# Rotary attention: two-bank row maxima, and 32-term row products of two heads on two row groups

## The chip, the cores and the metric

One Trainium2 chip, eight NeuronCores. Each batch of two is worked on by four cores: every core computes all 1,024 tokens of its batch through the middle stages, and a quarter of them in the last ones. The cores exchange nothing in the stage that the change touches. The time is that of the slowest core, in microseconds (us).

## The reference, cut to what matters

The network adds eight blocks to a residual stream `x` of shape (2, 1024, 128), each on a layer norm of `x`: a state-space block, a local-attention transformer, a causal attention, the same transformer again, the **rotary attention** of this case, a sign-weight linear layer, a multi-head attention and the linear layer again. The rotary attention is

```
q = _apply_rope(to_heads(x @ Wq.T + bq))      # 16 heads of 8 dimensions
k = _apply_rope(to_heads(x @ Wk.T + bk))
v = to_heads(x @ Wv.T + bv)
scores = einsum('bhsd,bhed->bhse', q, k) / sqrt(8)
attn = softmax(scores)                        # over all 1024 keys, no mask
out = einsum('bhse,bhed->bhsd', attn, v)
return out.reshape(b, l, 128) @ Wo.T + bo
```

The softmax subtracts a maximum before `exp`. Any number near the true row maximum serves, since it cancels in the division.

## The kernel before, in words

Every engine runs a program of its own and waits for the others on semaphores. The stage is the class `Rope`; its methods `sp`, `pool`, `pe`, `act` and `dve` are those programs, written out by hand. PSUM has eight banks of 128 x 512 float32, called `bank[0]` to `bank[7]`, or `ps[:, i, :]`.

**Operands.** q and k are split into three bfloat16 parts each. A head's product q.k is the sum over all nine pairs of parts, 9 x 8 = 72 terms, so `ra_qs` and `ra_ks` hold 72 partitions of terms. They are filled by reading a DRAM tensor `parts` again and again (the function `load`, on the queue SP): 8 transfers for each of four *units* (a unit is four heads), 1,152 KB for each unit. Partition 72 of `ra_qs` holds the negated row maxima, partition 72 of `ra_ks` holds ones, so that a 73-term product gives scores that already have the maximum taken off.

**Sections.** The work is cut into eight sections z: four units times two halves of the queries (512 each). For a section there are three kinds of work.

- *Row products and row maxima.* `row(r)` multiplies 128 queries of one head with 512 keys (72 terms) into one bank, and VectorE takes the maximum along the bank (`row` in `dve`). A section has 32 of these. `maxima` joins the two halves and negates, `turn_maxima` transposes the 128 x 16 result on TensorE, ScalarE copies it, and SP's queue writes it to partition 72 of `ra_qs` (four transfers, counted in `maxima_loaded`).
- *Scores and exponentials.* In each of eight steps j (128 keys), `scores` computes two heads into two banks for a pair, and ScalarE's `exps` takes `exp` of both banks in one instruction of 1,024 columns. Two pairs of banks alternate: banks 0, 1 and banks 2, 3.
- *Values.* `attend(z, j)` multiplies the four heads' exponentials of a step with the values, four products side by side on four column groups (32 columns each), accumulated in bank 6. A column of ones gives the denominators. `sums` spreads them, ScalarE takes `Ln` and `exp(-.)` of them (`inverse`), VectorE multiplies (`output`).

**Order.** The row products run ahead: when step (z, j) starts, `rows_before(z, j)` of them have been issued, a whole section and 12 more. Row results, the transposed maxima and the sums share a ring of three banks (`RING`: 4, 5, 7). TensorE's order of a step is: pair 0 of the scores, one row product, pair 1, one row product, `attend` of the step before, two row products. Before the loop the first 44 row products run, each with a dummy product of 256 columns behind it (`warm`), then four dummy products of 512 columns. The last eight outputs `output` (projection with `Wo`) come at step j = 6 of the last section (four) and behind the last `attend` (three, then `sums`, then one).

## Time and profile before

| | us |
|---|---|
| Median of 3 runs | 1189.53 (1137.28 to 1224.39) |
| The profiled execution | 1139.73 |
| Its span, slowest core (core 1) | 1138.0 |
| The rotary stage's first row product | at 705.65 |
| Its first scores | at 740.04 |
| Its last `attend` | at 932.92 |

The page's first part gives the busy time of each engine over the whole span. Parts that list instructions by line give the number of them, the busy time of all, the mean duration of one in ns, and the time for which the engine stood idle just before, with what ended that. In the timeline each row starts with its start time and its length, both in us. A row with x2 covers two instructions: its length reaches from the start of the first to the end of the last. Products on TensorE overlap, one starts before the former has ended, so the distance between two starts is shorter than a duration.

### The profile page before, as it was taken

To read this page: it belongs to the slowest core of one execution; us is meant where nothing else is said; L and a number is where in the kernel's file an instruction comes from. 1 tells how busy PE (TensorE), PEld (TensorE's weight loads), DVE (VectorE), ACT (ScalarE), POOL (GpSimd) and SP (SyncE) were. 2 spreads that over 40 slices of the span, in tenths; PEclk is the share of its full clock that TensorE was granted. 3 is DMA by queue.
4 is the path that set the end of the run, shared out by engine and by line. 5 is a ranking of instruction groups with operands and counts; after the bars stand their busy time and mean duration, and the time that the engine had idled before them with its cause. 6 is when DMAs were issued, how large, how long until landed. Compare 5 with 4: busy or idle time off the path is not lost. (4 is left out here: it accounts for less than half of the span.)

```text
span 1138.0 us, 14926 instructions; the slowest of 8 cores (1125.1 to 1138.0 us)
## 1 busy us (share of the span) xinstructions
PE 966.3 (85%) x5785; PEld 485.7 (43%) x5785; DVE 611.7 (54%) x901; ACT 544.0 (48%) x745; POOL 124.5 (11%) x101
## 2 busy tenths in 40 slices
PE   4669777799999767889999777999999985799996
PEld 2335442444444223344444333622222222488885
DVE  0576663565665232556565342988888605434241
ACT  2433214566656324656677321076666762345442
POOL 1045944000000130000000030000000005000000
PEclk8788977999999889899999888999999998799999
DMA  6200005132231000331323026500000002200000
GB/s 190 102 1 1 0 1 153 39 94 68 60 89 25 14 1 9 91 92 38 89 61 71 1 73 130 83 1 1 1 1 1 1 1 84 43 2 1 2 1 8
DMA packets 20888, 48.97 MB, mean 43 GB/s; under 512 B 5465, under 2 KB 12049, under 8 KB 19473
## 3 DMA queue, kind: packets, MB, share of 16 engines
q1 hardware_dynamic: 20818, 48.01, 17.4%
q8 instruction: 47, 0.77, 0.3%
q14 instruction: 23, 0.19, 0.1%
HBM read 21.46 MB, written 1.72 MB: 20 GB/s over the span
## 5 line engine op out<-in xcount | busy, mean ns | idle before, releaser
L2050 DVE TENSOR_REDUCE ra_mx<-ps 128x1 f32<-128x512 f32 x256 | 162.1, 686 | 47.3 <-PE ps L1893 47.3
L1995 ACT ACTIVATE ra_pt<-ps 128x1024 f32<-128x1024 f32 x128 | 123.7, 1022 | 42.9 <-PE ps L1910 42.8
L1893 PE MATMUL ps<-ra_ks,ra_qs 72*128 72x512 bf16 x256 | 90.7, 385 | 8.7 <-DMA ra_ks<-parts 7.9
L1910 PE MATMUL ps<-ra_qs,ra_ks 73*128 73x512 bf16 x256 | 75.6, 380 | 4.7 <-ACT ra_pt L1995 4.5
L891 PE MATMUL ps<-sq,headw 64*64 64x512 f32 x256 | 63.6, 615 | 9.3 <-ACT pt L1060 9.3
L882 PE MATMUL ps<-hA,wl 128*128 128x512 f32 x128 | 64.8, 629 | 6.7 <-DVE nT L203 6.4
L1138 DVE TENSOR_TENSOR ab<-ps,rot 128x1024 f32<-128x1024 f32 x32 | 39.2, 1225 | 57.1 <-ACT sq L1047 37.3
L1923 PE MATMUL ps<-ra_pt,ra_vc 128*32 128x512 f32 x512 | 68.2, 605 | 0.6 <-ACT ra_pt L1995 0.6
L1424 PE MATMUL ps<-cm_qm,cm_kk 128*128 128x32 f32 (+7 forms) x256 | 55.5, 327 | 4.0 <-DVE cm_bm L1653 4.0
L1146 DVE TENSOR_TENSOR ab<-xw,rot 128x1024 f32<-128x1024 f32 x32 | 39.2, 1224 | 36.2 <-DMA xw<-xs 36.1
L1060 ACT ACTIVATE pt<-ps 128x1024 f32<-128x1024 f32 x32 | 32.8, 1026 | 52.9 <-PE ps L904 52.9
L1053 ACT ACTIVATE ps<-ps,cols 128x1024 f32<-128x1024 f32 x32 | 34.8, 1088 | 45.9 <-PE ps L891 45.9
L1537 ACT ACTIVATE cm_pt<-ps 128x64 f32<-128x64 f32 (+3 forms) x64 | 26.2, 409 | 62.8 <-PE ps L1432 62.6
L1156 DVE SCALAR_TENSOR_TENSOR qk<-ps,ab 128x1024 f32<-128x1024 f32 x32 | 39.2, 1225 | 25.5 <-ACT ps L1055 23.8
L1893 PEld LDWEIGHTS ps<-ra_ks,ra_qs 72*128 72x128 bf16 x256 | 21.0, 97 | 71.7 <-DVE ra_mx L2050 36.0
L967 PE MATMUL ps<-xcf,wl 128*128 128x512 f32 x96 | 46.7, 640 | 5.7 <-DVE xcf L1185 5.7
L1448 PE MATMUL ps<-cm_pt,cm_vc 128*128 128x32 f32 (+7 forms) x256 | 50.5, 325 | 0.0
L1424 PEld LDWEIGHTS ps<-cm_qm,cm_kk 128*128 128x128 f32 x256 | 42.4, 195 | 11.9 <-issue 8.0
L1045 ACT ACTIVATE xs<-ps 128x1024 f32<-128x1024 f32 x32 | 32.8, 1024 | 30.1 <-PE ps L882 30.1
L1865 PE MATMUL ps<-ra_wo,ident 128*128 128x256 f32 (+1 forms) x132 | 46.6, 461 | 0.0
L514 ACT ACTIVATE m_ev<-ps 128x512 f32<-128x512 f32 x32 | 19.1, 597 | 57.5 <-PE ps L400 57.5
L927 PEld LDWEIGHTS ps<-vs,pt 128*64 128x64 f32 x512 | 32.8, 139 | 26.2 <-issue 26.2
(266 smaller groups left out, 1800.6 us busy)
## 6 DMA issues: line engine op xcount, KB each, us to landing
xw<-xs SPq DMA_DIRECT2D x128, 128.0 KB, 2.3
vs<-va SPq DMA_DIRECT2D x24, 260.0 KB, 3.2
rot<-in_rot SPq DMA_DIRECT2D x2, 2048.0 KB, 15.7
wl<-in_wl SPq DMA_DIRECT2D x2, 1606.5 KB, 16.5
ra_qs<-parts SPq DMA_DIRECT2D x12, 192.0 KB
vs<-va SPq DMA_DIRECT2D x12, 130.0 KB, 3.6
parts<-ra_pc SPq DMA_DIRECT2D x6, 256.0 KB, 2.2
cm_w<-in_cm_w SPq DMA_DIRECT2D x1, 1536.0 KB, 7.2
```

Source lines behind the costliest of these rows:

```text
L882: mm = pe.matmul(bank[self.PROJ + j], wl[:, self.layer(u), w:w + P], hA[:, self.layer(u), u % NG * GW:(u % NG + 1) * GW], start=True, stop ...
L891: mm = pe.matmul(bank[self.NORM + j][r, :], headw[r, :], sq[r, j, :], start=True, stop=True)
L967: mm = pe.matmul(bank[b + x], wl[:, self.layer(u), w:w + P], xcf[:, :], start=True, stop=True)
L1138: v.tensor_tensor(ab[:, 0, :, :], ps[:, self.PROJ:self.PROJ + 2, :], rotl[l][:, 0, :, g * GW:(g + 1) * GW], ALU.mult).then_inc(self.rot_do ...
L1424: mm = pe.matmul(bank[e % 2][:, c0:c0 + q1 - q0], self.kk[:, n % 2, h, j * P:(j + 1) * P], self.qm[:, n % 2, h, q0:q1], start=h == 0, stop ...
L1448: mm = pe.matmul(bank[4 + u % 2][:, self.head_cols(h, q0 - base, q1 - base)], self.vc[:, n % 2, j, h, :], self.pt[:, e % 3, h * self.qw:h ...
L1865: pe.matmul(bank[6][:, 0:width], ident[:, :], self.wo[:, :, :].rearrange("p u f -> p (u f)")[:, 0:width], start=True, stop=True)
L1893: pe.matmul(bank[b], self.qs[0:self.TERMS, u, h, q0:q0 + P], self.ks[0:self.TERMS, u, h, a * GW:(a + 1) * GW], start=True, stop=True)\
L1910: mm = pe.matmul(bank[h], self.ks[0:self.TERMS + 1, u, h, j * P:(j + 1) * P], self.qs[0:self.TERMS + 1, u, h, half * GW:(half + 1) * GW], ...
L1923: mm = pe.matmul(bank[6][32 * h:32 * h + 32, :], self.vc[:, u, j, h, :], self.pt[:, e % 4, h % 2, :], start=j == 0, stop=j == TB - 1, skip ...
L1995: a.activation(self.pt[:, e % 4, :, :], ps[:, 2 * pair:2 * pair + 2, :], ACT.Exp, scale=float(RD) ** -0.5)\
L2050: v.tensor_reduce(self.mx2[:, z % 2, k:k + 1], bank[self.at("row", r)], AX_X, ALU.max).then_inc(self.max_done, 1)
```

## The change

Three things are changed together.

1. **Row products.** A row product takes 32 terms instead of 72: the 24 terms of q's three parts with k's first part, and 8 of q's first part with k's second. For the odd heads these 32 terms are copied to partitions 96 to 127 (`COPY`), for the even heads they are partitions 0 to 31 (`MAIN`). `row` now issues two products, one for each head of a pair, on two different row groups of TensorE and into two neighbouring banks, and VectorE takes both maxima in one instruction of 1,024 columns. A section has 16 such pairs. The rings are now two slots of two banks (`SLOTS`: banks 4, 5 and 6, 7). The scores still use all 73 terms.
2. **Scores and exponentials.** One head at a time: three banks (0, 1, 2) in turn, one `exp` of 512 columns for each head. The values accumulate in bank 3.
3. **Order.** In a step TensorE now runs three scores, one row pair, `attend` of the step before, one row pair, the fourth scores (the row pairs stand on both sides of the values). The projections with `Wo` are spread over steps 1 to 7 of the last section; one is left for the end.

The unit loads change with the first point: `ra_ks` repeats one part three times, and each unit has five more transfers' worth of copies (256 KB), 11 transfers instead of 8.

```diff
-            ROWS = 4 * GB * GW // P
+            ROWS = 2 * GB * GW // P
+            TILES = 4 * GW // P
...
+            MAIN, COPY = slice(0, 4 * RD), slice(96, 96 + 4 * RD)
...
                 for u in range(self.NU):
                     for b in range(self.PARTS):
-
-                        row = b * self.PARTS * RD
-                        load(self.qs, u, row, 0, self.PARTS, 0)
-                        load(self.ks, u, row, b, self.PARTS - b, 1)
-                        if b > 0:
-                            load(self.ks, u, row + (self.PARTS - b) * RD, 0, b, 1)
+                        load(self.qs, u, b * block, 0, 0, 1, self.PARTS)
+                        load(self.ks, u, b * block, 1, b, self.PARTS)
+                        if b == 1:
+                            odd = slice(1, 4, 2)
+                            load(self.qs, u, copy, 0, 0, 1, self.PARTS, heads=odd)
+                            load(self.qs, u, copy + block, 0, 0, 1, heads=odd)
+                            for h in (1, 3):
+                                load(self.ks, u, copy, 1, 0, self.PARTS, heads=slice(h, h + 1, 1))
+                            load(self.ks, u, copy + block, 1, 1, 1, heads=odd)
...
-            LOADS = 3 + 5
+            LOADS = 2 * PARTS + 5
...
-            RING = (4, 5, 7)
+            SLOTS = (4, 6)
+            OUT = (5, 7)
...
-                return min(self.ROWS * self.NZ, self.ROWS * (z + 1) + 4 * (j + self.AHEAD))
+                return min(self.ROWS * self.NZ, self.ROWS * (z + 1) + 2 * (j + self.AHEAD))
...
                     q0 = half * GW + i * P
-                    pe.matmul(bank[b], self.qs[0:self.TERMS, u, h, q0:q0 + P],
-                              self.ks[0:self.TERMS, u, h, a * GW:(a + 1) * GW], start=True, stop=True)\
-                        .then_inc(self.row_ready, 1)
+                    for e, terms in enumerate((self.MAIN, self.COPY)):
+                        mm = pe.matmul(bank[b + e], self.qs[terms, u, 2 * pair + e, q0:q0 + P],
+                                       self.ks[terms, u, 2 * pair + e, a * GW:(a + 1) * GW], start=True, stop=True)
+                    mm.then_inc(self.row_ready, 1)
...
-                def scores(z, j, pair, rows):
+                def scores(z, j, h):
                     u, half = divmod(z, GB)
-                    e = 2 * (TB * z + j) + pair
-                    if j == 0:
+                    e = 4 * (TB * z + j) + h
+                    if j == 0 and h == 0:
                         pe.wait_ge(self.maxima_loaded, 64 * (z + 1))
-                    need(pe, self.exp_done, e - 1)
-                    for h in (2 * pair, 2 * pair + 1):
-                        mm = pe.matmul(bank[h], self.ks[0:self.TERMS + 1, u, h, j * P:(j + 1) * P],
-                                       self.qs[0:self.TERMS + 1, u, h, half * GW:(half + 1) * GW], start=True, stop=True)
-                    mm.then_inc(self.score_ready, 1)
-                    for r in rows:
-                        row(r)
+                    need(pe, self.exp_done, e - 2)
+                    pe.matmul(bank[e % 3], self.ks[0:self.TERMS + 1, u, h, j * P:(j + 1) * P],
+                              self.qs[0:self.TERMS + 1, u, h, half * GW:(half + 1) * GW], start=True, stop=True)\
+                        .then_inc(self.score_ready, 1)
...
                     for j in range(TB):
-                        k0, k1 = self.rows_before(z, j), self.rows_before(z, j + 1)
-                        scores(z, j, 0, range(k0, min(k0 + 1, k1)))
-                        scores(z, j, 1, range(k0 + 1, min(k0 + 2, k1)))
+                        rows = iter(range(self.rows_before(z, j), self.rows_before(z, j + 1)))
+                        for h in range(3):
+                            scores(z, j, h)
+                        for r in rows:
+                            row(r)
+                            break
                         if j >= 1:
                             attend(z, j - 1)
                         elif z >= 1:
                             attend(z - 1, TB - 1)
-                        for r in range(k0 + 2, k1):
+                        for r in rows:
                             row(r)
+                        scores(z, j, 3)
...
-                        if j == TB - 2 and z == self.NZ - 1:
-                            output(0, range(self.NU))
+                        if z == self.NZ - 1 and j >= 1:
+                            g, u = divmod(j - 1, self.NU - 1) if j < TB - 1 else (0, self.NU - 1)
+                            output(g, u)
                 attend(self.NZ - 1, TB - 1)
-                output(1, range(self.NU - 1))
                 sums(self.NZ - 1)
-                output(1, range(self.NU - 1, self.NU))
+                output(1, self.NU - 1)
...
-                def exps(z, j, pair):
-                    e = 2 * (TB * z + j) + pair
+                def exps(z, j, h):
+                    e = 4 * (TB * z + j) + h
                     a.wait_ge(self.score_ready, e + 1)
-                    need(a, self.pv_ready, e // 2 - 1)
-                    a.activation(self.pt[:, e % 4, :, :], ps[:, 2 * pair:2 * pair + 2, :], ACT.Exp, scale=float(RD) ** -0.5)\
-                        .then_inc(self.exp_done, 1)
+                    need(a, self.pv_ready, e // 4 - 1)
+                    a.activation(self.pt[:, e % 8, :], bank[e % 3], ACT.Exp, scale=float(RD) ** -0.5).then_inc(self.exp_done, 1)
...
-                    v.tensor_reduce(self.mx2[:, z % 2, k:k + 1], bank[self.at("row", r)], AX_X, ALU.max).then_inc(self.max_done, 1)
+                    v.tensor_reduce(self.mx2[:, z % 2, a, 2 * pair:2 * pair + 2, i], ps[:, b:b + 2, :], AX_X, ALU.max)\
+                        .then_inc(self.max_done, 1)
```

TensorE's order in the loop, about one step of the middle of the stage. Before (L1910 are scores, L1893 row products, L1923 the values; what stands in brackets is what the instruction waits for):

```order
L1910 MATMUL ps<-ra_qs,ra_ks 128x512 [waits ra_exp_done]
L1910 MATMUL ps<-ra_qs,ra_ks 128x512
L1893 MATMUL ps<-ra_ks,ra_qs 128x512 [waits ra_max_done]
L1923 MATMUL ps<-ra_pt,ra_vc 32x512 [waits ra_exp_done]
L1923 MATMUL ps<-ra_pt,ra_vc 32x512 x3
L1893 MATMUL ps<-ra_ks,ra_qs 128x512 [waits ra_max_done] x2
```

The same place with the change (L1914 are scores, L1898 row products, L1925 the values):

```order
L1914 MATMUL ps<-ra_qs,ra_ks 128x512 [waits ra_exp_done] x4
L1898 MATMUL ps<-ra_ks,ra_qs 128x512 [waits ra_max_done]
L1898 MATMUL ps<-ra_ks,ra_qs 128x512
L1925 MATMUL ps<-ra_pt,ra_vc 32x512 [waits ra_exp_done]
L1925 MATMUL ps<-ra_pt,ra_vc 32x512 x3
L1898 MATMUL ps<-ra_ks,ra_qs 128x512 [waits ra_max_done]
L1898 MATMUL ps<-ra_ks,ra_qs 128x512
```

The four scores in a row are the fourth of one step and the first three of the next; every one of them now waits for an exponential, and a row pair stands on each side of the values.

The loads of the first unit on SP's queue, before:

```order
L1781 DMA ra_qs<-parts 24x4096
L1781 DMA ra_ks<-parts 24x4096
L1781 DMA ra_qs<-parts 24x4096
L1781 DMA ra_ks<-parts 16x4096
L1781 DMA ra_ks<-parts 8x4096
L1781 DMA ra_qs<-parts 24x4096
L1781 DMA ra_ks<-parts 8x4096
L1781 DMA ra_ks<-parts 16x4096
```

With the change:

```order
L1785 DMA ra_qs<-parts 24x4096
L1785 DMA ra_ks<-parts 24x1x4096
L1785 DMA ra_qs<-parts 24x4096
L1785 DMA ra_ks<-parts 24x1x4096
L1785 DMA ra_qs<-parts 24x2x1024
L1785 DMA ra_qs<-parts 8x2x1024
L1785 DMA ra_ks<-parts 24x1x1024 x2
L1785 DMA ra_ks<-parts 8x2x1024
L1785 DMA ra_qs<-parts 24x4096
L1785 DMA ra_ks<-parts 24x1x4096
```

The six 24x4096 loads are as large as all eight before; the five smaller ones, the copies for the odd heads, stand among them.

## Rows read from the trace of the kernel before

**Rows 1.** Top of the page: span, and busy time of each engine.

```profile
span 1138.0 us, 14926 instructions; the slowest of 8 cores (1125.1 to 1138.0 us)
PE 966.3 (85%) x5785; PEld 485.7 (43%) x5785; DVE 611.7 (54%) x901; ACT 544.0 (48%) x745; POOL 124.5 (11%) x101
```

**Rows 2.** Windows: us, busy by engine, TensorE's granted clock, DMA share, GB/s.

```profile
780.00:800.00 20.00, 19.18 (x105) 5.64 (x102) 16.43 (x27) 13.40 (x17) 0.00 (x0) 1.00 0.00 0
```

**Rows 3.** Costliest groups: operation, shapes, count, busy us, mean ns, idle before.

```profile
L2050 DVE TENSOR_REDUCE ra_mx<-ps 128x1 f32<-128x512 f32 x256 | 162.1, 686 | 47.3 <-PE ps L1893 47.3
...
L1138 DVE TENSOR_TENSOR ab<-ps,rot 128x1024 f32<-128x1024 f32 x32 | 39.2, 1225 | 57.1 <-ACT sq L1047 37.3
...
L514 ACT ACTIVATE m_ev<-ps 128x512 f32<-128x512 f32 x32 | 19.1, 597 | 57.5 <-PE ps L400 57.5
```

**Rows 4.** Timeline of one step: start, length, engine, line, count, idle before.

```profile
777.85 0.60 PE L1910 MATMUL ps<-ra_qs,ra_ks 73*128 73x512 bf16 x2
...
778.48 1.94 ACT L1995 ACTIVATE ra_pt<-ps 128x1024 f32<-128x1024 f32 x2 [0.90 <-PE ps L1910]
...
778.93 0.38 PE L1893 MATMUL ps<-ra_ks,ra_qs 72*128 72x512 bf16 x1
...
779.24 1.06 PE L1923 MATMUL ps<-ra_pt,ra_vc 128*32 128x512 f32 x8
...
780.24 0.39 PE L1893 MATMUL ps<-ra_ks,ra_qs 72*128 72x512 bf16 x1
```

**Rows 5.** Timeline: scores that wait for an exponential, in the last section.

```profile
919.08 3.75 ACT L1995 ACTIVATE ra_pt<-ps 128x1024 f32<-128x1024 f32 x4
...
921.05 0.60 PE L1910 MATMUL ps<-ra_qs,ra_ks 73*128 73x512 bf16 x2 [0.31 <-ACT ra_pt L1995]
```

**Rows 6.** Timeline: 64 x 64 tiles of another stage; a run of full float32 products.

```profile
303.36 1.09 PE L904 MATMUL ps<-qk 64*64 64x128 f32 x32
...
682.17 15.19 PE L1865 MATMUL ps<-ra_wo,ident 128*128 128x512 f32 x35
```

**Rows 7.** Timeline: the last `attend` of sections 0 and 5.

```profile
763.58 1.06 PE L1923 MATMUL ps<-ra_pt,ra_vc 128*32 128x512 f32 x8
...
888.88 1.07 PE L1923 MATMUL ps<-ra_pt,ra_vc 128*32 128x512 f32 x8
```

**Rows 8.** Timeline: last `attend` of section 6, two steps of section 7, its end.

```profile
910.55 1.07 PE L1923 MATMUL ps<-ra_pt,ra_vc 128*32 128x512 f32 x8
...
913.79 1.07 PE L1923 MATMUL ps<-ra_pt,ra_vc 128*32 128x512 f32 x8
...
915.75 1.07 PE L1923 MATMUL ps<-ra_pt,ra_vc 128*32 128x512 f32 x8
...
932.92 1.07 PE L1923 MATMUL ps<-ra_pt,ra_vc 128*32 128x512 f32 x8 [0.60 <-ACT ra_pt L1995]
...
934.05 0.60 ACT L2001 ACTIVATE ra_rd<-ps 128x512 f32<-128x512 f32 x1 [1.19 <-PE ps L1923]
...
936.59 1.02 PE L1930 MATMUL ps<-ra_rd,ra_sel 128*128 128x512 f32 x2
```

**Rows 9.** Timeline: first load, first row product, row maxima, first scores.

```profile
691.34 0.31 SPq L1781 DMA_DIRECT2D ra_qs<-parts  x1
...
705.65 0.59 PE L1893 MATMUL ps<-ra_ks,ra_qs 72*128 72x512 bf16 x1 [7.86 <-DMA ra_ks<-parts]
...
710.04 18.95 DVE L2050 TENSOR_REDUCE ra_mx<-ps 128x1 f32<-128x512 f32 x29 [0.51 <-PE ps L1893]
...
740.04 0.60 PE L1910 MATMUL ps<-ra_qs,ra_ks 73*128 73x512 bf16 x2
```

**Rows 10.** Window of 1 us, columns as in Rows 2: where the loads end.

```profile
733.00:734.00 1.00, 1.00 (x7) 0.68 (x5) 1.00 (x3) 0.00 (x0) 0.00 (x0) 1.00 0.13 18
```

**Rows 11.** Timeline: a section's maxima go out, and the scores wait for them.

```profile
905.88 2.42 SPq L1796 DMA_DIRECT2D ra_qs<-ra_mt  x4
...
909.34 0.11 PEld L1910 LDWEIGHTS ps<-ra_qs,ra_ks 73*128 73x128 bf16 x2 [0.86 <-DMA ra_qs<-ra_mt]
```

More of the change, by code:

```diff
@@ L1775, in sp, with load @@
                 sp.wait_ge(self.parts_stored, 16 * self.PARTS * NG)
-                def load(dst, u, row, first, count, qk):
-                    src = bass.AP(parts.tensor, ((qk * self.PARTS + first) * P + 4 * u) * S,
-                                  [[RH * S, count * RD], [S, 4], [1, S]])
-                    sp.dma_start(dst[row:row + count * RD, u, :, :], src).then_inc(self.unit_loaded[u], 16)
+                def load(dst, u, row, qk, part, repeats, count=1, heads=slice(0, 4, 1)):
+                    start = ((qk * self.PARTS + part) * P + 4 * u + heads.start) * S
+                    src = bass.AP(parts.tensor, start, [[0, repeats]] * (repeats > 1) +
+                                  [[RH * S, count * RD], [heads.step * S, len(range(4)[heads])], [1, S]])
+                    sp.dma_start(dst[row:row + repeats * count * RD, u, heads, :], src).then_inc(self.unit_loaded[u], 16)
+                block, copy = self.PARTS * RD, self.COPY.start
                 for u in range(self.NU):
                     for b in range(self.PARTS):
-                        row = b * self.PARTS * RD
-                        load(self.qs, u, row, 0, self.PARTS, 0)
-                        load(self.ks, u, row, b, self.PARTS - b, 1)
-                        if b > 0:
-                            load(self.ks, u, row + (self.PARTS - b) * RD, 0, b, 1)
+                        load(self.qs, u, b * block, 0, 0, 1, self.PARTS)
[7 more added lines that the diff above has]
+                            load(self.ks, u, copy + block, 1, 1, 1, heads=odd)
                 for z in range(self.NZ):
```

59 lines of the change are left out of this document (29 added, 30 removed).

## The prediction

> **What bounds the kernel now.** The page's top gives the whole: TensorE is busy for 85% of a span of 1138.0 us [rows 1]. The profiled execution took 1139.73 us, 1.7 more than its span; the median of the runs shown, 1189.53, lies 4% above it, and one of the three runs (1137.28) agrees with it. I sum against 1139.7. Everything that the change touches lies between the first load (691.3) and the end of the rotary stage (some 5 us behind 936.6) [rows 8, 9].
>
> Inside the loop the windows show TensorE busy 19.2 of 20 us at full clock, VectorE 16.4, ScalarE 13.4 [rows 2]. TensorE sets the pace. The timeline of one step shows what it is made of [rows 4]: bf16 products of 512 columns start 0.22 apart (0.60 for two, less one's 0.38); the values start 0.31 behind a row product, so 0.09 is lost as TensorE goes over to 32-column tiles; the next row product starts 1.00 behind them, where four float32 products side by side need 0.87 (a float32 product of 512 columns costs 0.43 for each of its two passes [rows 6]), so 0.13 is lost going back. A step is 8 x 0.217 + 0.09 + 1.00 = 2.83 us. Five sections take 888.88 - 763.58 = 125.3, 25.06 each [rows 7]: 22.67 of steps, and 2.39 for the copy, the sums and the transposed maxima. VectorE's 32 reductions at (18.95 - 0.69) / 28 = 0.652 apart [rows 9] fill 20.9 of those 25.06.
>
> **The row maxima.** A two-bank reduction is not in the trace; the nearest row is a VectorE instruction on 128x1024 from PSUM, 1225 ns against 686 for one bank [rows 3]. Back to back that is 1.19, as reductions start 0.034 earlier than their length. Two for a step are 2.38 instead of 2.61: VectorE gets 1.8 us a section. It was not the bound, so this is worth nothing by itself.
>
> **The row products.** Do two products on row groups 0 and 3 run at once? The trace has 64x64 tiles: 32 float32 instructions, 960 columns for each of two row halves, in 1.09 us [rows 6]; one after the other they would need 2 x 960 x 2 passes x 0.43/512 = 3.2. Pairs that share columns but not rows do run together. So I take 0.22 for a pair, upper bound 0.43. TensorE's row work falls from 0.87 to 0.43 a step, but a pair needs another tiling than the scores. The order lists of the two kernels show two boundaries more: scores to rows, rows to scores. At 0.09 each [rows 4] that is 0.18; bounds 0, and 0.38 - 0.217 = 0.16 each, a product's whole tail.
> The Trainium skill says in "TensorEngine Tiling (Array Packing)", Key Properties, that changing the tiling mode drains TensorE. This speaks against the change; a drain of the full tail would make the step 0.15 longer than I take it, 8 us over 53 steps. The 0.09 of this trace is milder than that, and decides.
>
> **The new wait.** This is the main term. Scores e need the bank of scores e - 3. So the third scores of a step wait for the exponential of the *fourth scores of the step before*, issued only three products earlier. Its price, link by link:
> - start of the fourth scores to start of ScalarE: second start of the pair 777.85 + 0.22 = 778.07, ScalarE at 778.48: 0.41 [rows 4];
> - an `exp` on 512 columns: 0.60 [rows 3];
> - its end to TensorE's start: four exponentials of 1.02 in 3.75 start 0.91 apart, the second ends at 921.01, the scores start at 921.05: 0.04 [rows 5].
>
> That is 1.05, while TensorE has 3 x 0.217 = 0.65 to do: 0.40 idle. Then the third scores (0.217 + 0.09), a row pair (0.217 + 0.09), the values with the way back 1.00, a row pair (0.217 + 0.09), and the fourth scores. The loop closes at 1.05 + 0.31 + 0.31 + 1.00 + 0.31 = **2.98 us a step**, against 2.83. ScalarE does not set it: 512 columns less save 0.43 [rows 3] of the 0.91 spacing, so 4 x 0.49 = 1.96. The rows gained 0.43, the wait and the boundaries take 0.58.
> Part of a section's extras falls into the idle 0.40. The sums cost 0.87 on TensorE, 0.47 outside it, and 0.16 as `Ln` and `exp` hold ScalarE; the copy waits for the values and pushes two exponentials, 0.39; the maxima and the division fall on VectorE together and hold the transposition and the next row pair, 0.43. Sum 1.45 (bounds 0.4 and today's 2.39). A section is 8 x 2.98 + 1.45 = 25.3.
>
> **The loads.** Each unit has 1,408 KB instead of 1,152. All 4.72 MB took from 691.3 to about 733.3 [rows 9, 10], 0.112 MB/us; 1.05 MB more is 9.3 us: they end at 742.6. The first unit took 14.3 us [rows 9], now 17.5: the first row pair starts at 708.8. Then 22 pairs at VectorE's 1.19 and four dummy products of 0.87 put TensorE at the loop at 738.5 (740.04 before). But it needs section 0's maxima, four transfers sent about 731 on the queue on which the loads stand, and before they landed only after the loads too, with nothing lost. Last issue to landing takes 3.46 - 2.42 = 1.0 in a quiet stretch [rows 11]: 743.6. I take this, **+3.6**; bounds -1.5 (the maxima are not held) and +5.6 (an idle TensorE restarts at 1.2 GHz and gives away 2 us).
> The Trainium skill, "DMA: Bandwidth & Descriptors", Queues, rings and completion order, says that each DMA engine consumes a queue's descriptors in ring order. By that rule the maxima stand behind the loads; without it the sum would be 5.1 lower.
>
> **The sum**, in us:
> - loop start +3.6;
> - section 0: from the first scores to its last `attend` 23.54 now [rows 7, 9]; with it the first `attend` comes after a step without values (third scores at 0.43, two row pairs, fourth scores at 1.27, then the wait of 1.05 and 0.62) at 2.94, then 7 x 2.98 and 0.43 for the transposition, 24.2: +0.7;
> - sections 1 to 5: 5 x (25.3 - 25.06) = +1.2;
> - section 6: 21.67 now [rows 7, 8]. The rows end in its fifth step. A step without rows is 1.05 + 0.31 + 1.00 = 2.36 (1.96 now [rows 8]): 4 x 2.98 + 2.67 (one row pair behind the values left) + 3 x 2.36 + 1.1 (copy, sums, a little for the transposition) = 22.8: +1.1;
> - section 7: 22.37 now [rows 8], with four projections in one place. Now each projection of 0.87 makes a step 0.22 + 0.87 + 0.65 + 0.09 + 1.00 = 2.83, the wait being covered: 3.03 (no projection, but the copy pushes the exponentials by 0.67) + 5 x 2.83 + 3.70 (with the sums) + 2.17 (values 1.00, fourth scores 0.22, a projection 0.87, boundary 0.09) = 23.05: +0.7;
> - the end: three projections no longer stand between the last values and the sums. The copy ends at 934.65, the sums start at 934.7 instead of 936.59 [rows 8]: -1.9.
>
> Together +5.4: **1145 us**, and this is no change: a measurement of this kernel tells about 2%, 23 us.
>
> **Rivals.**
> *A. The pairs run one after the other* (slower). No row shows two bf16 products of full rate on all column groups at once; the tiles of [rows 6] are float32, at half the rate into PSUM. Every pair then takes 0.217 more, on the closed loop: 106 pairs, 23 us, 1168. It decides from 0.17 a pair on: 18 us more and the 5.4 pass 2%. The same end is reached if a boundary drains fully (+0.07 on two new and two old ones, up to 15 us) and the clock drops. Against it: the concurrency that is there for columns and for 64-row halves. Chance 0.16.
> *B. The boundaries are free and the loads hold nothing.* The loop closes at 2.80, 53 x 0.18 = 9.5 less (53 steps have rows: eight in each of six sections, five in section 6), and 5.1 less at the start: 1131. For it: VectorE has room, and the 0.09 was seen only at the 32-column tiles. Chance 0.17, no change.
> *C. The wait is shorter than its links*, so that TensorE's own work, 2.98 - 0.40 = 2.58, sets the step (VectorE's 2.38 is close behind): 53 x 0.40 = 21 less, 1124; with free boundaries 1116, faster by over 2%. The links are each measured, which speaks against it. Chance 0.08, half of it faster.
> *D. The change doesn't do what it says*, as when the pairs were not issued together: the order lists show them in twos with one wait; no chance of its own.
>
> **Chances.** Forecast 0.59, B 0.17, C 0.08, A 0.16; of the forecast's own part 0.02 is over 23 us. Faster 0.04, same 0.78, slower 0.18. The range goes from B's 1131 to C's 1124, and on the other side to A's 1168 with 10 more for boundaries at their upper bound (+8) and the cold restart (+2): 1124 to 1178.
>
> **What would show it.** Distance between `attend` starts in mid-section 2.98 (2.83 before; 3.41 means A, 2.80 B, 2.58 C). Before the third scores an idle 0.4 with the exponential as releaser; the two products of a pair starting within 0.05. ScalarE about 0.49 apart, VectorE idle 0.6 a step. First row product 3 us later behind the first load, first scores waiting on the transfer of the maxima, `sums` of section 7 about 1.8 behind the last `attend` (3.67 before). Wrong would be a row pair that VectorE holds, or a loop in which the granted clock leaves 1.00 as TensorE is busy less.

## The result, and the profile after

The changed kernel took 1154.56 us (median of four runs, 1153.6 to 1155.69); the kernel before, run beside it, 1137.22 to 1224.39. The ratio, from the undisturbed runs alone, is **1.0139 [1.0100, 1.0178]**: 1.4% slower, some 16 us, where +5.4 us and no change were forecast. That is below the 2% which the forecast took for the limit of what a measurement of this kernel tells, but with an interval of 0.4% to either side it is clear of no change. The page of the changed kernel (core 2), against [rows 1, 3]:

```profile
span 1151.8 us, 14931 instructions; the slowest of 8 cores (1143.2 to 1151.8 us)
PE 962.4 (84%) x5700; PEld 467.5 (41%) x5741; DVE 605.0 (53%) x773; ACT 552.2 (48%) x873; POOL 125.8 (11%) x101
...
L2056 DVE TENSOR_REDUCE ra_mx<-ps 128x2 f32<-128x1024 f32 x128 | 156.2, 1225 | 69.0 <-PE ps L1898 64.8
L1999 ACT ACTIVATE ra_pt<-ps 128x512 f32<-128x512 f32 x256 | 133.3, 601 | 55.0 <-PE ps L1914 54.9
L1914 PE MATMUL ps<-ra_qs,ra_ks 73*128 73x512 bf16 x256 | 80.1, 384 | 12.0 <-ACT ra_pt L1999 10.5
```

One step in mid-section, against [rows 4] (start, length, engine, line, operation, count, idle before):

```profile
800.05 1.06 PE L1925 MATMUL ps<-ra_pt,ra_vc 128*32 128x512 f32 x8
...
801.04 0.39 PE L1898 MATMUL ps<-ra_ks,ra_qs 32*128 32x512 bf16 x2
...
801.37 0.82 PE L1914 MATMUL ps<-ra_qs,ra_ks 73*128 73x512 bf16 x3
801.79 1.57 ACT L1999 ACTIVATE ra_pt<-ps 128x512 f32<-128x512 f32 x3 [0.97 <-PE ps L1914]
...
802.45 0.39 PE L1914 MATMUL ps<-ra_qs,ra_ks 73*128 73x512 bf16 x1 [0.26 <-ACT ra_pt L1999]
...
802.77 0.39 PE L1898 MATMUL ps<-ra_ks,ra_qs 32*128 32x512 bf16 x2
...
803.09 0.64 PE L1925 MATMUL ps<-ra_pt,ra_vc 128*32 128x512 f32 x4
```

Start to start the forecast's closed loop can be read off: values 0.99, row pair 0.33, fourth scores to third scores 1.08, 0.32, row pair 0.32 = 3.04 us. Two products of a pair take 0.39, as one does: they run together. The third scores wait for the exponential. The row puts 0.26 to this wait, since it counts from the end of the scores before; start to start it is 1.08 less the 3 x 0.217 of three products, 0.43, where 0.40 was forecast.

The start of the loop is another matter. TensorE's share and clock (columns as in [rows 2]) from the wait for the loads on, and the timeline there, against [rows 9]:

```profile
700.00:710.00 10.00, 0.00 (x0) 0.00 (x0) 0.00 (x0) 0.00 (x0) 0.00 (x0) 0.50 0.48 122
710.00:720.00 10.00, 8.54 (x22) 3.13 (x22) 6.02 (x5) 0.00 (x0) 0.00 (x0) 0.50 0.34 109
720.00:730.00 10.00, 10.00 (x24) 3.54 (x24) 7.22 (x7) 0.00 (x0) 0.00 (x0) 0.50 0.28 95
730.00:740.00 10.00, 10.00 (x25) 3.62 (x24) 7.58 (x9) 0.00 (x0) 0.00 (x0) 0.50 0.27 87
740.00:750.00 10.00, 10.00 (x24) 4.13 (x24) 6.52 (x6) 0.27 (x1) 0.00 (x0) 0.50 0.14 56
750.00:760.00 10.00, 9.54 (x44) 2.79 (x42) 5.04 (x5) 5.33 (x11) 0.00 (x0) 0.95 0.00 0
```

```profile
708.07 3.29 SPq L1785 DMA_DIRECT2D ra_ks<-parts  x1
...
711.47 0.61 PE L1898 MATMUL ps<-ra_ks,ra_qs 32*128 32x512 bf16 x2 [14.01 <-DMA ra_ks<-parts]
712.00 1.22 PE L1869 MATMUL ps<-ra_wo,ident 128*128 128x256 f32 x2
...
713.16 0.61 PE L1898 MATMUL ps<-ra_ks,ra_qs 32*128 32x512 bf16 x2
...
747.74 5.71 PE L1869 MATMUL ps<-ra_wo,ident 128*128 128x256 f32 x10
...
753.28 0.81 PE L1914 MATMUL ps<-ra_qs,ra_ks 73*128 73x512 bf16 x3
```

The first load was sent at 691.02, so the first row pair comes 20.45 behind it (forecast 17.5). TensorE then works at 0.50, 1.2 GHz, through all 22 pairs: 0.53 for a pair and 1.16 for the filling product of 256 columns (as two passes), 1.69 a pair where VectorE's 1.19 was forecast. In the kernel before the clock was back at 1.00 within five us of its first row product:

```profile
705.00:710.00 5.00, 4.35 (x11) 2.96 (x12) 2.07 (x3) 0.00 (x0) 0.00 (x0) 0.52 0.74 107
710.00:720.00 10.00, 10.00 (x47) 7.27 (x47) 9.96 (x16) 0.00 (x0) 0.00 (x0) 1.00 0.77 104
```

The cores reach the stage up to 10 us apart, so kernels are compared by stretches of each core. Each column of the table is the stretch from the event of the column before it to its own, the last one the whole from the first load to the last sums, as the median of the eight cores in us. It covers the experiments too, which the next sections explain; "filling" are the dummy products of the start, "deferred" means later units' loads sent later.

| kernel | first load to first row | to first scores | to last attend | to last sums | in all |
|---|---|---|---|---|---|
| before | 13.55 | 34.75 | 193.30 | 3.65 | 245.35 |
| changed | 21.05 | 42.05 | 197.60 | 1.90 | 263.20 |
| e1 changed loads alone | 20.65 | 38.30 | 202.05 | 3.60 | 264.60 |
| e5 loads' pattern alone | 19.40 | 34.85 | 193.40 | 3.60 | 251.50 |
| e13 pattern, three parts | 19.75 | 35.05 | 193.30 | 3.65 | 251.60 |
| e9 pattern, 8 rows each | 15.10 | 34.85 | 193.30 | 3.60 | 246.95 |
| e6 e1, ten products of 512 | 20.65 | 39.85 | 193.35 | 3.60 | 257.60 |
| e2 changed, rows over 72 | 20.75 | 38.45 | 214.15 | 1.90 | 275.80 |
| e3 changed, filling 512 | 20.85 | 38.10 | 216.2 | 1.90 | 277.05 |
| e4 changed, no filling | 20.65 | 37.90 | 216.65 | 1.90 | 277.25 |
| e8 changed, deferred, 512 | 16.70 | 36.25 | 197.60 | 1.90 | 252.85 |
| e10 e8, 8 rows each | 15.25 | 37.10 | 197.60 | 1.90 | 251.80 |
| e14 e10, filling 256 | 14.95 | 42.15 | 197.60 | 1.90 | 257.15 |
| e12 before, deferred | 11.50 | 34.25 | 193.30 | 3.65 | 242.70 |
| e7 changed, fourth scores early | 20.70 | 41.50 | 212.30 | 1.90 | 276.50 |
| e11 e10, fourth scores early | 15.10 | 37.10 | 243.95 | 1.90 | 298.00 |

So the change cost +7.5, +7.3, +4.3 and -1.75 in the four stretches. These add up to 17.35; the medians of the whole stage lie 17.85 apart, as medians don't add exactly. The rest of the program is about 2 shorter in the changed kernel's trace, which nothing in the change explains.

### The profile page after: what moved, and what is told of

It reads as the page before. It is cut to its first block and busy times, and to the rows that moved or that the text cites. A ratio compares the mean times of both kernels' runs of the same rounds, so it can differ in the third digit from the quotient of the medians.

```text
span 1151.8 us, 14931 instructions; the slowest of 8 cores (1143.2 to 1151.8 us)
## 1 busy us (share of the span) xinstructions
PE 962.4 (84%) x5700; PEld 467.5 (41%) x5741; DVE 605.0 (53%) x773; ACT 552.2 (48%) x873; POOL 125.8 (11%) x101
## 5 line engine op out<-in xcount | busy, mean ns | idle before, releaser
L2056 DVE TENSOR_REDUCE ra_mx<-ps 128x2 f32<-128x1024 f32 x128 | 156.2, 1225 | 69.0 <-PE ps L1898 64.8
L1999 ACT ACTIVATE ra_pt<-ps 128x512 f32<-128x512 f32 x256 | 133.3, 601 | 55.0 <-PE ps L1914 54.9
L1914 PE MATMUL ps<-ra_qs,ra_ks 73*128 73x512 bf16 x256 | 80.1, 384 | 12.0 <-ACT ra_pt L1999 10.5
L1925 PE MATMUL ps<-ra_pt,ra_vc 128*32 128x512 f32 x512 | 68.2, 605 | 0.0
L1898 PE MATMUL ps<-ra_ks,ra_qs 32*128 32x512 bf16 x256 | 54.3, 422 | 14.8 <-DMA ra_ks<-parts 14.0
L1156 DVE SCALAR_TENSOR_TENSOR qk<-ps,ab 128x1024 f32<-128x1024 f32 x32 | 39.2, 1225 | 27.3 <-ACT ps L1055 25.5
L1914 PEld LDWEIGHTS ps<-ra_qs,ra_ks 73*128 73x128 bf16 x256 | 21.2, 97 | 74.2 <-ACT ra_pt L1999 52.9
L1898 PEld LDWEIGHTS ps<-ra_ks,ra_qs 32*128 32x128 bf16 x256 | 12.2, 92 | 86.2 <-issue 68.2
L1869 PE MATMUL ps<-ra_wo,ident 128*128 128x512 f32 (+1 forms) x88 | 47.0, 667 | 0.0
L1045 ACT ACTIVATE xs<-ps 128x1024 f32<-128x1024 f32 x32 | 32.8, 1024 | 28.1 <-PE ps L882 28.1
```

Of the source, the lines that this page charges most:

```text
L1869: pe.matmul(bank[3][:, 0:width], ident[:, :], self.wo[:, :, :].rearrange("p u f -> p (u f)")[:, 0:width], start=True, stop=True)
L1898: mm = pe.matmul(bank[b + e], self.qs[terms, u, 2 * pair + e, q0:q0 + P], self.ks[terms, u, 2 * pair + e, a * GW:(a + 1) * GW], start=True ...
L1914: pe.matmul(bank[e % 3], self.ks[0:self.TERMS + 1, u, h, j * P:(j + 1) * P], self.qs[0:self.TERMS + 1, u, h, half * GW:(half + 1) * GW], s ...
L1925: mm = pe.matmul(bank[3][32 * h:32 * h + 32, :], self.vc[:, u, j, h, :], self.pt[:, e % 8, :], start=j == 0, stop=j == TB - 1, skip_group_ ...
L1999: a.activation(self.pt[:, e % 8, :], bank[e % 3], ACT.Exp, scale=float(RD) ** -0.5).then_inc(self.exp_done, 1)
L2056: v.tensor_reduce(self.mx2[:, z % 2, a, 2 * pair:2 * pair + 2, i], ps[:, b:b + 2, :], AX_X, ALU.max)\
```

## Experiments: the loads

**e1.** The kernel before with the changed kernel's loads, copies included.

```diff
-                        load(self.qs, u, row, 0, self.PARTS, 0)
-                        load(self.ks, u, row, b, self.PARTS - b, 1)
+                        load(self.qs, u, b * block, 0, 0, 1, self.PARTS)
+                        load(self.ks, u, b * block, 1, b, self.PARTS)
+                        if b == 1:
...
-            LOADS = 3 + 5
+            LOADS = 2 * PARTS + 5
```

> The kernel before with nothing changed but the unit loads, which are those of the changed kernel (256 KB more for each unit, in 11 transfers). Theory (two causes at the stage's start: the loads delay the first row product, and the 32-term row pairs leave TensorE's clock at 1.2 GHz): the first row product comes 20 to 21 us behind the first load instead of 14.3, the clock rises to full within 5 us of it as before, first row product to first scores stays 34 to 35 us, the whole is 6 to 7 us slower than before. Rival (the longer idle time ahead of the first row product, or the traffic of the loads, is what keeps the clock low): the granted clock stays at 0.50 through the 44 row products, which then take 44 x 1.28 = 56 us, and the whole is over 25 us slower.

Ratio 1.0167 [1.013, 1.0205], 19 us where 6 to 7 were expected: the loads alone cost more than the whole change. Of the 19.25 in the stage 7.1 are in the first row and 3.55 ahead of the first scores, where TensorE now stands idle for the maxima; the other 8.75 are in the loop, which then runs "cold", at 1.2 GHz. Here on core 2:

```profile
744.75 0.72 PE L1916 MATMUL ps<-ra_qs,ra_ks 73*128 73x512 bf16 x2 [4.57 <-DMA ra_qs<-ra_mt]
```

```profile
740.00:750.00 10.00, 5.43 (x15) 1.90 (x14) 3.23 (x5) 3.07 (x3) 0.00 (x0) 0.75 0.03 14
750.00:760.00 10.00, 10.00 (x32) 2.28 (x31) 4.70 (x8) 3.36 (x4) 0.00 (x0) 0.50 0.00 0
760.00:770.00 10.00, 10.00 (x34) 2.27 (x33) 4.87 (x8) 3.98 (x5) 0.00 (x0) 0.55 0.01 2
```

The scores wait for the maxima's transfer, 58.9 behind the first load (e2 to e4: 58.5 to 59.2); the forecast had 52.3.

**e6.** e1 with ten filling products of 512 columns instead of four ahead of the loop.

```diff
-                warm(4, GW)
+                warm(10, GW)
```

> The kernel of e1 (before, with the changed loads) with ten dummy products of 512 columns ahead of the loop instead of four, so that TensorE is busy while it waits for the first maxima (4.6 us idle in e1). Theory (the idle time ahead of the loop drops the clock, and the loop starts at 1.2 GHz and stays there for 10 to 30 us): the granted clock is 1.00 from the first scores on, first scores to last attend is 193.3 us on every core as before, against 196 to 206 in e1; the whole is 5 to 9 us faster than e1. Rival (the loop of e1 is slow for another reason, such as the traffic of the loads): 196 to 206 us again.

Ratio 1.0111 [1.0077, 1.0146]. The clock is 1.00 through the loop, which takes 193.35 as before, on every core. The 8.75 that e1's loop lost came from the idle stretch ahead of it. The ten products bring the first scores 1.55 later than e1's, so 7.0 of it are gained.

**e5.** The kernel before; only the keys' rows hold one part three times in each block. No copies, the same bytes: the edit of e1 without the block `if b == 1`.

> The kernel before with the changed kernel's six large loads a unit (ks repeats one part three times) and without the five copies for the odd heads: as many bytes as before (1,152 KB a unit). Theory (the pattern that reads one part of k three times is what slows the loads): the first row product comes 18 to 20 us behind the first load as in e1, and the stage is 10 us longer than before. Rival (bytes and number of transfers, in proportion): 13.5 us as before, the loads end as before, the time is that of the kernel before within 0.3%.

Ratio 1.0075 [1.0051, 1.0099]. The pattern alone brings the first row 5.85 later, and the stage is 6.15 longer where 10 were expected; the copies add 1.25 to the first row (e1). While the loads run, the rate falls from some 120 to some 100 GB/s, but the DMA share to less than half. Before (core 1), then e5 (core 4):

```profile
695.00:700.00 5.00, 2.79 (x7) 0.95 (x5) 0.00 (x0) 0.00 (x0) 0.00 (x0) 1.00 0.86 123
700.00:705.00 5.00, 0.00 (x0) 0.00 (x0) 0.00 (x0) 0.00 (x0) 0.00 (x0) 0.80 0.81 120
```

```profile
690.00:695.00 5.00, 0.00 (x0) 0.00 (x0) 0.00 (x0) 0.00 (x0) 0.00 (x0) 0.81 0.76 144
695.00:700.00 5.00, 0.00 (x0) 0.00 (x0) 0.00 (x0) 0.00 (x0) 0.00 (x0) 0.50 0.35 98
700.00:705.00 5.00, 3.38 (x9) 2.33 (x10) 1.58 (x3) 0.00 (x0) 0.00 (x0) 0.50 0.34 105
```

**e9.** e5 with each repetition a transfer of its own.

```diff
-                        load(self.ks, u, b * block, 1, b, self.PARTS)
+                        for i in range(self.PARTS):
+                            load(self.ks, u, b * block + i * RD, 1, b, 1)
```

> The kernel before; as in e5 the keys' rows hold one part three times in each block and nothing is copied, but each repetition is a transfer of its own of 8 rows (9 for the keys and 3 for the queries of a unit, where e5 has 3 and 3). Same bytes as before and as e5. In e5 the first row stood 19.40 us behind the first load (median of the cores), in the kernel before 13.55. Theory A (the form of a transfer that reads its 8 rows three times over is what is slow): first row 12 to 15 behind the first load, and from the first load to the last sums 245 to 248. Theory B (the repeated reading of the same bytes is slow, however it is cut): first row 18 to 20, 250 to 253. Theory C (more transfers of fewer rows cost by their number): above 20.

Ratio 1.0009 [0.9967, 1.0051]. 15.10, just above A's range, with 4.3 of the 5.85 back. The share (core 4) is high again at nearly e5's rate, and the longest issue takes 0.57 us, where e5's took 3.67:

```profile
695.00:700.00 5.00, 0.00 (x0) 0.00 (x0) 0.00 (x0) 0.00 (x0) 0.00 (x0) 0.95 0.77 107
700.00:705.00 5.00, 1.75 (x5) 1.22 (x6) 0.69 (x1) 0.00 (x0) 0.00 (x0) 0.50 0.73 107
```

On core 5 the first scores still waited 2.24 for the maxima, and its loop took 202.9.

**e13.** Again three entries on the outermost axis, but of three different parts, so that nothing is read twice. The row products then hold other values than the computation needs; only the times are of use.

```diff
-                        load(self.ks, u, b * block, 1, b, self.PARTS)
+                        src = bass.AP(parts.tensor, (P + 4 * u) * S, [[2 * P * S, self.PARTS], [RH * S, RD], [S, 4], [1, S]])
+                        sp.dma_start(self.ks[b * block:(b + 1) * block, u, :, :], src).then_inc(self.unit_loaded[u], 16)
```

> The kernel before; each of the keys' three blocks in a unit is one transfer of 24 rows as in e5, with three entries on its outermost axis, but the three are different parts (the second of the queries and the first and third of the keys: a part of the computation is replaced by other values), so that no byte is read twice within a transfer. e5 (the same shape, one part read three times) had the first row 19.40 us behind the first load and a DMA share of 0.35 at 98 GB/s late in the first unit; e9 (8 rows outermost) 15.10 and 0.75; before 13.55. Theory A (the length of a transfer's outermost axis is what counts: three entries keep it on few of the 16 engines): first row 18.5 to 20.5, DMA share 0.3 to 0.4 once the other transfers have gone. Theory B (reading the same bytes three times in a transfer is slow): first row 13 to 15, share 0.7 or more.

Ratio 1.0047 [1.0029, 1.0065], first row 19.75, share 0.28 (core 4):

```profile
700.00:705.00 5.00, 0.00 (x0) 0.00 (x0) 0.00 (x0) 0.00 (x0) 0.00 (x0) 0.50 0.28 93
```

The repeated reading is innocent; the outermost axis of three is what costs. This is a rule of the Trainium skill, "DMA: Bandwidth & Descriptors", Why a DMA increments its semaphore by 16 and not by 1: a transfer is spread over the largest number up to 16 that divides the slowest dimension (of those longer than one) of both sides, the lowest-numbered engines first. By it every keys' transfer of 24 rows with three entries outermost runs on the same three engines, and 8 rows on eight. The shares of 0.28 to 0.35 against 0.73 to 0.77 agree; which engines they were no run here shows.

**e12.** The kernel before, its loads for units 1 to 3 sent behind the maxima of sections 0 to 2.

```diff
-                for u in range(self.NU):
+                def unit(u):
...
+                unit(0)
                 for z in range(self.NZ):
...
+                    if z + 1 < self.NU:
+                        unit(z + 1)
```

> The kernel before in all but the place of its loads: those of units 1 to 3 are sent behind the maxima of sections 0 to 2. In the kernel before: 13.55 from the first load to the first row, 34.75 to the first scores, 193.30 to the last attend, 3.65 to the last sums, 245.35 in all. If the loads of later units hold the first row and the maxima: first row 9 to 12, then 33 to 34.8, in all 240 to 244, ratio 0.99 to 1.00. If unit 0's own loads take their time alone (a few engines end late, as e8 with 16.7 hints): first row 12.5 to 13.6, in all 244 to 245.4, ratio 1.00.

Ratio **0.9960 [0.9924, 0.9996]**, first row 11.50, in all 242.70, 2.65 less than before on the median of the cores. Of the gain 2.05 is the first row's: later units' loads no longer run beside unit 0's. It is the one version here that is faster than the kernel before, by so little that its interval just leaves out no change.

## Experiments: the start and the loop

**e3, e4.** The changed kernel with the start's filling products 512 wide, and without them.

```diff
-                    warm(1, GW // 2)
+                    warm(1, GW)
```

That is e3; e4 leaves the line out.

> The changed kernel with dummy products of 512 columns instead of 256 behind each row pair of the start. Theory (what counts is how large a share of the time full-array products fill): the share rises from 0.85 / 1.69 to 1.71 / 2.54, the clock rises within some 6 us, a pair then takes 0.27 + 0.87 + 0.17 = 1.31 us, first row product to first scores about 34 us instead of 41.8, the whole 6 to 8 us faster than the changed kernel. Rival (each change of tiling keeps the clock low, however much lies between): clock 0.50, a pair 2.54 us, the start 60 us, the whole 17 us slower.

> The changed kernel without a dummy product behind the row pairs of the start (the four behind all pairs stay). Theory: the clock stays at 0.50, but a pair of 0.53 us at 1.2 GHz no longer sets the pace; VectorE does with 1.19 us. 22 pairs take 26 us instead of 37, the four dummy products run at 1.2 GHz (6.8 us instead of 5.5), and the first steps of the loop too; in sum 7 to 9 us faster than the changed kernel. If the maxima of the first section wait behind the loads, TensorE stands until about 748 and only 4 to 5 of it are left. Rival (the loads themselves pace the start through the queue): no gain.

Ratios 1.0338 [1.0256, 1.0419] and 1.0290 [1.0240, 1.0340]. Both were expected to gain on the changed kernel, 6 to 8 and 7 to 9 us; in the stage both are 14 slower. With 512 columns the clock rises in the start. But then TensorE is early, idles 1.1 to 3.3 us for the maxima, and on six cores the clock falls as the loop starts (core 1):

```profile
720.00:730.00 10.00, 10.00 (x30) 2.74 (x28) 8.95 (x8) 0.00 (x0) 0.00 (x0) 1.00 0.27 92
...
750.00:760.00 10.00, 9.80 (x37) 1.64 (x38) 6.03 (x5) 5.20 (x11) 0.00 (x0) 0.58 0.01 2
...
770.00:780.00 10.00, 10.00 (x35) 1.72 (x34) 5.40 (x7) 4.38 (x9) 0.00 (x0) 0.50 0.00 0
790.00:800.00 10.00, 10.00 (x33) 2.06 (x33) 5.20 (x5) 4.33 (x9) 0.00 (x0) 0.53 0.00 0
```

On cores 2 and 3 it stayed at 1.00 and the loop took 197.6. The length of the wait alone does not decide: core 1 lost the clock behind 1.37, core 2 kept it behind 1.74. Without the wait (e8 below, with the same filling) all eight cores keep it. Without filling, VectorE runs at full pace but the clock is 0.50 in the start and for some 50 us of the loop. The changed kernel's slow start thus covered a worse loss: it left no idle stretch before the loop.

**e2.** The changed kernel with both products of a pair over 72 rows on the same row group, one after the other.

```diff
-                    for e, terms in enumerate((self.MAIN, self.COPY)):
+                    for e, terms in enumerate((slice(0, self.TERMS), slice(0, self.TERMS))):
```

> The changed kernel with row products of 72 terms, both heads of a pair on partitions 0 to 71 and so one after the other; loads and order as changed. Theory (the tiled 32-term pairs keep the clock low): the clock rises within 6 us of the first row pair, the 22 pairs of the start then come at VectorE's 1.19 us, first row product to first scores is about 31 us instead of 41.8. In the loop a step is 1.05 + 0.22 + 0.43 + 0.09 + 1.00 + 0.43 = 3.22 us against 3.04, 53 steps cost 9.5 us. Sum: about 1 us faster than the changed kernel, 12 to 13 slower than the kernel before. Rival (the clock stays low because TensorE waits for VectorE's two slots between pairs, whatever the terms): clock 0.50 in the start, a pair 0.85 + 1.16 = 2.0 us, the start 44 us, the whole 10 us slower than the changed kernel.

Ratio 1.0359 [1.0312, 1.0407]. In the stage it is 12.6 longer than the changed kernel, where about 1 less was expected: the start is 3.9 shorter, the loop 16.55 longer. Some 11 of these are the pairs one after the other (a section at full clock takes 27.02 against 25.35), the rest is again a cold start of the loop behind an idle wait (8.16 on core 1), which the expectation did not count. Two things can be read from it. At full clock a step takes 3.26 (values at 814.56 and 817.82) against 3.04: serial pairs cost 0.22, as rival A had it. And in the start, with the same filling products, the clock comes up, which it does not with pairs on 32 rows (core 1):

```profile
710.00:720.00 10.00, 9.63 (x34) 5.13 (x33) 8.76 (x8) 0.00 (x0) 0.00 (x0) 0.82 0.35 107
720.00:730.00 10.00, 9.17 (x37) 4.30 (x36) 9.93 (x12) 0.00 (x0) 0.00 (x0) 1.00 0.32 103
```

**e8, e10, e14.** The changed kernel with the loads deferred as in e12. e8 and e10 fill with 512 columns, e14 with 256; e10 and e14 also send repetitions as transfers of 8 rows, as e9 does.

```diff
-                for u in range(self.NU):
+                def unit(u):
...
+                    if z + 1 < self.NU:
+                        unit(z + 1)
...
-                    warm(1, GW // 2)
+                    warm(1, GW)
```

> The changed kernel with the loads of units 1, 2 and 3 sent behind the maxima of sections 0, 1 and 2, and dummy products of 512 columns in the start as in e3. Theory (the maxima of section 0 stand behind the loads of all units, and the wait for them drops the clock): first row pair 13 to 17 us behind the first load, a pair then 1.31 us, first row pair to first scores 32 to 34 us with no wait for the maxima, clock 1.00 from there, loop 197.6. First load to last sums 246 to 250 us against 263.2 of the changed kernel and 245.4 before. Rival (the first unit's own loads are slow by their pattern): 20 us to the first row pair, 252 to 256 in all.

> The changed kernel as in e8 (the loads of units 1 to 3 sent behind the maxima of sections 0 to 2, the start's filling matmuls 512 wide), with every threefold repetition as three transfers of 8 rows, in the copies too. e8 had the first row 16.7 behind the first load, 36.25 from there to the first scores, 197.60 to the last attend, 252.85 to the last sums. If the form of the transfer is at fault: first row 12 to 14, to the last sums 248 to 251, ratio of before to this kernel 1.00. If the repeated reading itself is: first row 16 to 18, 252 to 254, ratio 1.01. If transfers cost by their number (18 for a unit where the changed kernel has 11): first row above 18.

> As e10 (the changed kernel, loads of units 1 to 3 behind maxima, repetitions as transfers of 8 rows), with the start's filling matmuls back at 256 columns as in the changed kernel. e10 had the granted clock at 1.00 from some 5 us behind the first row on, 37.1 us from the first row to the first scores, 251.80 from load to last sums. Theory A (row pairs on 32 rows with a filling matmul of 256 columns between them leave the clock at 0.50, whatever the transfers do): 0.50 through the 22 pairs at a distance of 1.69, 41.5 to 42.5 to the first scores, 255.5 to 257.5 in all, ratio to before 1.010 to 1.015. Theory B (the clock stayed low because of the loads that ran beside the start): it rises to 1.00 within 10 us of the first row, pairs at VectorE's 1.19 to 1.25, 31 to 35 to the first scores, 246 to 250 in all.

Ratios 1.0108 [1.0053, 1.0162], 1.0070 [1.0030, 1.0110] and 1.0102 [1.0077, 1.0127]. With the loads deferred the maxima land in time, and the loop runs at full clock on all cores: e10 is 11.4 below the changed kernel in the stage. The stages of e8 and e10, 252.85 and 251.80, lie above what was expected (246 to 250, 248 to 251). The split gave only 1.45 here (16.70 to 15.25), where 4.3 were gained in e9; in these kernels a unit's copies are split too, and why the gain is smaller stays open. e14 settles the clock. Up to 730 no load runs beside its pairs (DMA share 0.00), and it stays at 0.50 with TensorE busy throughout (core 4):

```profile
710.00:720.00 10.00, 10.00 (x26) 3.63 (x24) 7.27 (x6) 0.00 (x0) 0.00 (x0) 0.50 0.00 0
720.00:730.00 10.00, 10.00 (x24) 3.53 (x23) 7.55 (x9) 0.00 (x0) 0.00 (x0) 0.50 0.00 0
```

Pairs 1.69 apart again (716.52, 718.21, 719.90), 42.15 to the first scores. So it is the pairs with short filling between them, and not the loads. What it is about the pairs is not separated: against e2's they have fewer rows, run at once and take less time.

**e7, e11.** The fourth scores directly behind the values, to take the new wait away; e7 from the changed kernel, e11 from e10.

```diff
+                        scores(z, j, 3)
                         for r in rows:
                             row(r)
-                        scores(z, j, 3)
```

> The changed kernel with the fourth scores of a step issued directly behind the values, ahead of the second row pair. Theory (the closed loop from the fourth scores over their exponential to the next third scores sets the step): the row pair, 0.31, now lies beside the exponential. The loop closes at 1.05 + 0.31 + 0.31 + 1.00 = 2.67, and what TensorE has to do behind the fourth scores, 0.31 + 0.31 + 0.43, is 1.05 too; attend starts lie 2.67 to 2.75 apart against 3.04, first scores to last attend is 179 to 183 us instead of 197.6, on every core. Rival (TensorE's own work and the changes of tiling set the step): 3.0 as before.

> As e10, and the fourth scores of a step stand directly behind the values, ahead of the second row pair. In e7, the changed kernel with that order alone, four cores took 193.3 from the first scores to the last attend and four took 231 to 244 with the granted clock at 0.50 for some 120 us. If that fall came from the state in which the changed kernel's start left the clock, a full clock from the first scores on should hold it: 193 to 194 on all cores, to the last sums 244 to 247, ratio 0.99 to 1.00. If it comes from the waits inside the loop (the transposition of the maxima waits for VectorE there), cores fall again: some at 225 or more, ratio 1.02 or above or unclear.

The runs of e7 lie too far apart for a ratio (1193 to 1277 us); e11 has 1.0630 [1.0528, 1.0733]. The wait goes: a step at full clock takes 2.72 (e7, core 1):

```profile
814.66 1.06 PE L1925 MATMUL ps<-ra_pt,ra_vc 128*32 128x512 f32 x8
...
817.38 1.07 PE L1925 MATMUL ps<-ra_pt,ra_vc 128*32 128x512 f32 x8
```

A loop that keeps the clock takes 193.3 (e7 on cores 0, 1, 6, 7; e11 on core 4). That is only 4.3 less than 197.6 where 53 x 0.32 = 17 would be hoped for, because copy, sums and transposition now show in full: a section takes 24.90, 3.14 more than eight steps of 2.72, where the changed kernel's 25.35 is 1.03 more than eight of 3.04. The 179 to 183 expected of e7 had left this out. On the other cores the clock falls inside the loop and stays down. In e11 (core 0) it fell some 2 us behind the place where the transposition waits 0.77 for VectorE:

```profile
781.52 0.22 PE L1910 MATMUL ps<-identb,ra_negm 128*16 128x128 bf16 x1 [0.77 <-DVE ra_mx L2061]
```

```profile
780.00:785.00 5.00, 4.08 (x24) 0.91 (x20) 3.82 (x4) 2.44 (x5) 0.00 (x0) 0.85 0.01 2
785.00:790.00 5.00, 5.00 (x18) 0.82 (x18) 2.45 (x2) 2.25 (x5) 0.00 (x0) 0.50 0.64 115
```

Seven of e11's eight loops took 242 to 274. Its start was warm, so the state that the start leaves is not the cause. Whether the transposition's wait is, was not tried; by itself it is not enough, as core 4, which keeps the clock, waits there as well (six times, 4.0 in all). What drops the clock inside this loop stays open.

## Why the prediction was wrong

**The step that failed is the term "loop start +3.6".** Measured it is 7.5 + 7.3 = 14.8, 11.2 above the forecast. Of this 10.65 comes with the loads alone (e1: 20.65 + 38.30 against 13.55 + 34.75), the other 4.15 with the pairs of the changed kernel. The forecast of no change did not hold. The range held the time (1124 to 1178, 1154.56 measured), but by luck: its upper side was drawn for pairs in series and drained boundaries, which did not come, and gave the start only 2 us of its own.

- *First row, 17.5 forecast, 20.45 on core 2, +7.5 on the median of the cores against +3.2.* The loads were priced by bytes alone, with the rate of the old transfers [rows 9]. Bytes did cost what was forecast or less (copies 1.25). The changed shape of the keys' transfers was not priced at all: 5.85 (e5), for the outermost axis of three (e13, e9). The list of changed lines showed it, `[[0, repeats]]` in front.
- *The hold behind the loads.* The mechanism was right: e1 shows the maxima landing last, and scores that wait for them. With the loads slower, it ends at 58.9 behind the first load instead of 52.3. That such a wait also drops the clock for what follows stood in the forecast as 2 us of range; in e1's loop it cost 8.75 (e6).
- *22 pairs at 1.19.* They took 1.69, as the clock stayed at 1.2 GHz (e14). The forecast took the kernel before's recovery for granted. From the first pair (711.47) to the last filling product (747.74) it is 36.3, and that product and the four of 512 columns behind it take 5.5 more; only in these did the clock come back (0.52 from 750 to 751, 1.00 from 751 on). So long a start hid the hold, and the trace of the changed kernel shows no wait for the maxima, a sign of the forecast that is missing; another, the first row 3 us later, came as 7.5. Against e1's 38.30 the cold start costs 3.75.

**What held.**
- *The new wait:* 1.05 forecast from fourth to third scores, 1.08 measured, and what ends it is the exponential, as forecast. Step 3.04 against 2.98; step without rows 2.40 against 2.36; step of section 7 2.83 against 2.83. A section is 25.35 (777.74 to 803.09) against 25.3, but here two misses cancel: eight steps are 0.5 longer than forecast, and what a section has beside them is 1.03 and not 1.45. In all the loop cost 4.3 against 0.7 + 1.2 + 1.1 + 0.7 = 3.7 (0.9, 1.4, 1.2 and 0.7 on the profiled cores).
- *Boundaries:* 0.10 each, between a product's 0.217 and the 0.32 to 0.33 seen. The Trainium skill, "TensorEngine Tiling (Array Packing)", Key Properties, says that a change of mode drains TensorE; the trace agrees as far as each change costs these 0.10, but a drain of the full tail, which the forecast priced at 0.15 a step, is not seen.
- *Pairs together* (rival A falls; its price of 0.22 is confirmed by e2). *Reduction* of 1,024 columns 1225 ns, as taken.
- *The end:* the sums start 1.87 behind the last values; -1.75 against -1.9.

```profile
950.41 1.06 PE L1925 MATMUL ps<-ra_pt,ra_vc 128*32 128x512 f32 x8
...
952.28 1.10 PE L1932 MATMUL ps<-ra_rd,ra_sel 128*128 128x512 f32 x2 [0.81 <-ACT ra_rd L2004]
```

Rival B, free boundaries and no hold, and C, a shorter wait, show nowhere in the changed kernel. B's half about the loads is what e8 and e10 had to build.

## What to carry to other kernels

Price a changed load by its shape before its bytes: count the entries on its outermost axis, and read the DMA share beside GB/s: here 0.35 at some 100 GB/s (e5) went with a late first row, 0.75 at 107 (e9) did not. When a change makes TensorE's work lighter ahead of a loop, ask which clock that stretch and the loop's start will run at; a short idle wait there can cost more than the wait itself. And judge a change to one place against the slack behind it: a faster start was a loss in e3, until the loads were moved.

## What the runs showed of the hardware

- TensorE busy without a gap for the 37 us of 22 pairs stayed at 1.2 GHz, where the work was pairs of 32-row tiles with float32 products of 256 columns between them (e14). With filling of 512 columns (e10), or 72-row products one after the other (e2), it came back within some 10 us. The Trainium skill, "TensorE: Matmul & The Clock Gate", Part 1, says that activity releases the throttle; how busy TensorE looks in the profile is not the whole of it here.
- Once down, the clock stayed at 0.50 for some 50 us (e3, e4) with TensorE busy 10.00 of 10 us, while the same loop, entered without a wait, kept it (e8, e10, and the changed kernel). With the fourth scores early it fell inside the loop although that was entered at 1.00, and stayed down for some 95 to 200 us (e7, e11), TensorE busy 20.00 of 20 us.
- How long TensorE stood idle did not foretell it: 1.37 us before a loop was enough on one core, 1.74 was not on another (e3).
- Two bf16 products on row groups 0 and 3 with all 128 columns each finish in the time of one, 0.39.
